# Graph attention block on eight cores: the weight product ahead of the first y product, the loads in a new order, one cast on another engine

## The edit

The weight product M is the first product on TensorE. Its extra column is split into gcn_hi and gcn_lo before y of group 0, so y of both groups has 386 columns, and row_to_all, row_sum, row_col and row_bc are gone. The loads for M are issued before those of x and gcn_w; w2T's first part is issued by ScalarE, all others by SyncE. VectorE, and no longer ScalarE, makes the high part of x of group 0. There are 12 warm-up matmuls in place of 8. z of group 0 is computed chunk by chunk into col_ps and z of group 1 into row_ps (before, the other way round). GpSimd splits w2T before gcn_w, and adds the bias to all eight tiles of x after the first attention.

```diff
@@ -14,7 +14,7 @@
 CORES = 8
 NEG = -1000000000.0
 LN_EPS = 1e-05
-WARM_UPS = 8
+WARM_UPS = 12
 def adj_resnorm_kernel(
@@ -160,8 +157,7 @@
         col_ps = ps("col_ps", [P, KC, TOK])
         row_ps = ps("row_ps", [P, TILES, 512])
         m_ps = col_ps[:, :, 0:YW]
-        z_ps = (row_ps[:, 1:TILES, :], col_ps)
-        row_bc_ps = row_ps[:, 0, 0:HID]
+        z_ps = (col_ps, row_ps[:, 1:TILES, :])
         c1_row_ps = att_ps[:].rearrange("p t n -> p (t n)")[:, 0:HID]
         c12_sum_ps = att_ps[:, TILES - 1, NODES:NODES + KC]
@@ -196,16 +192,14 @@
         gcn_hi_ready, gcn_lo_ready = sem("gcn_hi_ready"), sem("gcn_lo_ready")
         wo_hi_ready, wo_lo_ready = sem("wo_hi_ready"), sem("wo_lo_ready")
         pad_zeroed = sem("pad_zeroed")
-        row_col_ready = sem("row_col_ready")
         row_hi_ready, row_lo_ready = sem("row_hi_ready"), sem("row_lo_ready")
-        x_hi_ready = sem("x_hi_ready")
+        x_hi_ready = [sem(f"x{g}_hi_ready") for g in range(GROUPS)]
         x_lo_ready = [sem(f"x{g}_lo_ready") for g in range(GROUPS)]
         xb_ready = sem("xb_ready")
         z_done, z_ready = sem("z_done"), sem("z_ready")
         y_done, y_ready = sem("y_done"), sem("y_ready")
-        row_bc_ready, row_bc_done, row_sum_ready = sem("row_bc_ready"), sem("row_bc_done"), sem("row_sum_ready")
         row_ready = sem("row_ready")
         rel_done = sem("rel_done")
         neg_mask_ready = sem("neg_mask_ready")
@@ -281,14 +275,15 @@
         @block.sync
         def _(sp):
-            for k in range(KC):
-                sp.dma_start(gcn_sb[:, k, :], gcn_w[:, k, :]).then_inc(gcn_in[k], 16)
-                sp.dma_start(xT_sb[0][:, k, :], xT[0, :, k, :]).then_inc(x0_in[k], 16)
             sp.dma_start(w2e_emb_sb[:], w2e_emb).then_inc(w2e_emb_in, 16)
             for e in range(KC):
-                sp.dma_start(w2T_sb[:, e, 0:HID], w21T[:, e, 0, :]).then_inc(w2_in[e], 16)
                 sp.dma_start(w1T_sb[:, e, :], w21T[:, e, 1, :]).then_inc(w1_in[e], 16)
+                if e >= 1:
+                    sp.dma_start(w2T_sb[:, e, 0:HID], w21T[:, e, 0, :]).then_inc(w2_in[e], 16)
             sp.dma_start(w1e_emb_sb[:], w1e_emb).then_inc(w1e_emb_in, 16)
+            for k in range(KC):
+                sp.dma_start(xT_sb[0][:, k, :], xT[0, :, k, :]).then_inc(x0_in[k], 16)
+                sp.dma_start(gcn_sb[:, k, :], gcn_w[:, k, :]).then_inc(gcn_in[k], 16)
             sp.dma_start(w2n_sb, w2n).then_inc(w2n_in, 16)
             sp.dma_start(xT_sb[1][:], xT[1]).then_inc(x1_in, 16)
             sp.dma_start(adj_sb[:].rearrange("p g t n -> p g (t n)"),
@@ -332,19 +327,18 @@
                                     pattern=[[-1, P]], channel_multiplier=1).then_inc(consts_ready, 1)
             nc.gpsimd.memset(attn[:], 0.0).then_inc(attn_zeroed, 1)
             nc.gpsimd.memset(attnT[:], 0.0).then_inc(first_attnT_zeroed, 1)
+            for e in range(KC):
+                pool.wait_ge(w2_hi_ready, e + 1)
+                nc.gpsimd.tensor_tensor(w2T_lo[:, e, :], w2T_sb[:, e, :], w2T_hi[:, e, :].bitcast(F32),
+                                        ALU.subtract).then_inc(w2_lo_ready, 1)
             for k in range(KC):
                 pool.wait_ge(gcn_hi_ready, k + 1)
                 nc.gpsimd.tensor_tensor(gcn_lo[:, k, 0:HID], gcn_sb[:, k, :], gcn_hi[:, k, 0:HID].bitcast(F32),
                                         ALU.subtract).then_inc(gcn_lo_ready, 1)
-            for e in range(KC):
-                pool.wait_ge(w2_hi_ready, e + 1)
-                nc.gpsimd.tensor_tensor(w2T_lo[:, e, :], w2T_sb[:, e, :], w2T_hi[:, e, :].bitcast(F32),
-                                        ALU.subtract).then_inc(w2_lo_ready, 1)
             for c in range(KC):
-                pool.wait_ge(x_hi_ready, KC + c + 1)
+                pool.wait_ge(x_hi_ready[1], c + 1)
                 nc.gpsimd.tensor_tensor(xT_lo[1][:, c, :], xT_sb[1][:, c, :], xT_hi[1][:, c, :].bitcast(F32),
                                         ALU.subtract).then_inc(x_lo_ready[1], 1)
             pool.wait_ge(wo_hi_ready, 1)
@@ -355,15 +349,11 @@
             def bias_tile(g, t):
                 nc.gpsimd.tensor_tensor(xb[g][:, t, :], xb[g][:, t, :], wo_b_sb[:], ALU.add).then_inc(xb_ready, 1)
-            for t in range(TILES):
-                pool.wait_ge(row_sum_ready, t + 1)
-                bias_tile(0, t)
             pool.wait_ge(attn_ready, 2)
-            pool.wait_ge(xn_in[1], 16)
-            for t in range(TILES):
-                bias_tile(1, t)
+            for g in range(GROUPS):
+                pool.wait_ge(xn_in[g], 16)
+                for t in range(TILES):
+                    bias_tile(g, t)
             for n in range(GROUPS * TILES):
                 t = n % TILES
                 pool.wait_ge(var_ready, n + 1)
@@ -388,6 +378,7 @@
         @block.scalar
         def _(act):
+            act.dma_start(w2T_sb[:, 0, 0:HID], w21T[:, 0, 0, :]).then_inc(w2_in[0], 16)
             act.wait_ge(ones_ready, 1)
             nc.scalar.activation(act_warm[:], ones[:, 0:1], ACT.Exp).then_inc(act_warmed, 1)
@@ -397,27 +388,21 @@
             def y_tile(g, t):
                 act.wait_ge(y_done, TILES * g + t + 1)
-                columns = HID if g == 0 else YW
-                nc.scalar.activation(y_sb[g][:, t, 0:columns], row_ps[:, t, 0:columns], ACT.Identity).then_inc(y_ready, 1)
+                nc.scalar.activation(y_sb[g][:, t, :], row_ps[:, t, 0:YW], ACT.Identity).then_inc(y_ready, 1)
+            for e in range(KC):
+                w1_part(e)
             for k in range(KC):
                 act.wait_ge(gcn_in[k], 16)
                 nc.scalar.activation(gcn_hi[:, k, 0:HID], gcn_sb[:, k, :], ACT.Identity).then_inc(gcn_hi_ready, 1)
-                act.wait_ge(x0_in[k], 16)
-                nc.scalar.activation(xT_hi[0][:, k, :], xT_sb[0][:, k, :], ACT.Identity).then_inc(x_hi_ready, 1)
-            w1_part(0)
-            w1_part(1)
-            y_tile(0, 0)
-            y_tile(0, 1)
-            w1_part(2)
-            y_tile(0, 2)
-            y_tile(0, 3)
+            act.wait_ge(row_lo_ready, 1)
             for c in range(KC):
-                act.wait_ge(m_ps_done, c + 1)
                 nc.scalar.activation(m_hi[:, c, :], m_ps[:, c, 0:HID], ACT.Identity).then_inc(m_hi_ready, 1)
             act.wait_ge(x1_in, 16)
             for c in range(KC):
-                nc.scalar.activation(xT_hi[1][:, c, :], xT_sb[1][:, c, :], ACT.Identity).then_inc(x_hi_ready, 1)
+                nc.scalar.activation(xT_hi[1][:, c, :], xT_sb[1][:, c, :], ACT.Identity).then_inc(x_hi_ready[1], 1)
+            for t in range(TILES):
+                y_tile(0, t)
             act.wait_ge(wo_in, 16)
             nc.scalar.activation(wo_hi[:], wo_sb[:], ACT.Identity).then_inc(wo_hi_ready, 1)
@@ -504,11 +489,6 @@
             nc.vector.memset(ones[:], 1.0).then_inc(ones_ready, 1)
             for padded in (w2T_sb[:], gcn_hi[:].bitcast(F32), gcn_lo[:].bitcast(F32)):
                 nc.vector.memset(padded[:, :, HID + 1:YW], 0.0).then_inc(pad_zeroed, 1)
-            for k in range(KC):
-                dve.wait_ge(x_hi_ready, k + 1)
-                nc.vector.tensor_tensor(xT_lo[0][:, k, :], xT_sb[0][:, k, :], xT_hi[0][:, k, :].bitcast(F32),
-                                        ALU.subtract).then_inc(x_lo_ready[0], 1)
             dve.wait_ge(w2e_emb_in, 16)
             for c in range(KC):
                 nc.vector.scalar_tensor_tensor(out=products[:, c * DEP:(c + 1) * DEP], in0=w2e_emb_sb[:, c, :], scalar=1.0,
@@ -525,19 +505,32 @@
                                         ALU.subtract).then_inc(w1_lo_ready, 1)
             dve.wait_ge(w1e_emb_in, 16)
             nc.vector.tensor_copy(emb1[:], w1e_emb_sb[:, HID:HID + 1].to_broadcast([DEP, P])).then_inc(emb1_ready, 1)
+            def x0_high(k):
+                dve.wait_ge(x0_in[k], 16)
+                nc.vector.tensor_copy(xT_hi[0][:, k, :], xT_sb[0][:, k, :]).then_inc(x_hi_ready[0], 1)
+            def x0_low(k):
+                dve.wait_ge(x_hi_ready[0], k + 1)
+                nc.vector.tensor_tensor(xT_lo[0][:, k, :], xT_sb[0][:, k, :], xT_hi[0][:, k, :].bitcast(F32),
+                                        ALU.subtract).then_inc(x_lo_ready[0], 1)
+            x0_high(0)
+            dve.wait_ge(m_ps_done, KC)
+            nc.vector.tensor_copy(gcn_hi[:, :, HID:HID + 1], m_ps[:, :, HID:HID + 1]).then_inc(row_hi_ready, 1)
+            dve.wait_ge(row_hi_ready, 1)
+            nc.vector.tensor_tensor(gcn_lo[:, :, HID:HID + 1], m_ps[:, :, HID:HID + 1],
+                                    gcn_hi[:, :, HID:HID + 1].bitcast(F32), ALU.subtract).then_inc(row_lo_ready, 1)
+            x0_low(0)
+            for k in range(1, KC):
+                x0_high(k)
+                x0_low(k)
             for c in range(KC):
                 dve.wait_ge(m_hi_ready, c + 1)
                 nc.vector.tensor_tensor(m_lo[:, c, :], m_ps[:, c, 0:HID], m_hi[:, c, :].bitcast(F32),
```

(80 more changed lines are left out.)

## What the kernel has to compute

```python
adj = dep_type_matrix != 0
dep_emb = dep_emb_table[dep_type_matrix]
hi_t = einsum('bid,de->bie', h, W1_w[:HID])[:, :, None, :] + einsum('bijd,de->bije', dep_emb, W1_w[HID:]) + W1_b
hj_t = einsum('bjd,de->bje', h, W2_w[:HID])[:, None, :, :] + einsum('bijd,de->bije', dep_emb, W2_w[HID:]) + W2_b
relevance = sum(hi_t * hj_t, axis=-1)
A = softmax(where(adj, relevance, -1e9), axis=2)
h_syn = relu(einsum('bij,bjd->bid', A, h) @ gcn_w + gcn_b)      # 1 layer
out = layernorm(h + h_syn @ Wo_w + Wo_b)
```

## The kernel as it stood

| | |
|---|---|
| median of 3 runs | 73.25 us (72.59 to 77.62) |
| the profiled execution: time, span of the slowest core | 73.38 us, 70.8 us |
| TensorE busy | 58.8 us (83%) |
| VectorE, ScalarE, GpSimd busy | 43.4, 31.2, 28.8 us |
| DMA | 8.47 MB, mean 120 GB/s |
| chain that ended last | TensorE 54%, DMA 13%, VectorE 7%, ScalarE 4%, GpSimd 3% |
| TensorE busy in 5 to 15, 20 to 27, 31 to 57 us | 8.38 of 10, 7.00 of 7, 26.00 of 26 us |

### One profiled run, no edit

How to read it: one execution, slowest core, us unless ns; L and a number is a source line. 1 busy time by engine, 2 the same in 40 slices (tenths; PEclk the granted TensorE clock), 3 DMA queues, 4 the chain that set the end, 5 groups by cost and what they waited for, 6 DMA issues and landing times.

```text
span 70.8 us, 1159 instructions; the slowest of 8 cores (69.1 to 70.8 us)
## 1 busy us (share of the span) xinstructions
PE 58.8 (83%) x401; PEld 53.2 (75%) x401; DVE 43.4 (61%) x121; ACT 31.2 (44%) x64; POOL 28.8 (41%) x41
## 2 busy tenths in 40 slices
PE   4979399979899999869999999999999999970000
PEld 4959199955878889458889999899999999960000
DVE  1003058559299974999379238368997796988400
ACT  5350660267396309420654368222512689074000
POOL 5350450455019995991019900000007550476100
PEclk9999999999999999999999999999999999999855
DMA  0898999999999972000000000000000001715630
GB/s 0 245 114 212 277 275 240 316 362 341 324 311 293 170 258 104 0 5 0 0 0 9 0 0 0 0 0 0 5 9 0 0 0 45 288 40 192 234 100 13
DMA packets 4390, 8.47 MB, mean 120 GB/s; under 512 B 605, under 2 KB 3358, under 8 KB 4382
## 3 DMA queue, kind: packets, MB, share of 16 engines
q1 hardware_dynamic: 4382, 8.36, 39.9%
HBM read 6.79 MB, written 1.57 MB: 118 GB/s over the span
## 4 chain that ended last, share of the span: by engine, by line
PE 54%; DMA 13%; DVE 7%; SPq 6%; ACT 4%; issue 4%; POOL 3%; POOLq 0%
DMA w1T_sb<-in_w21T_dram 13%; PE col_ps L915 8%; PE row_ps L791 6%; PE row_ps L792 6%; PE row_ps L793 6%; PE att_ps L902 4%; PE col_ps L791 3%; DVE products L564 3%; PE row_ps L860 3%; PE row_ps L855 3%; PE row_ps L856 3%; PE col_ps L793 3%; PE col_ps L792 3%; ACT normed L459 2%; DVE w1T_lo L524 2%
## 5 line engine op out<-in xcount | busy, mean ns | idle before, releaser
L373 POOL TENSOR_TENSOR rstd<-var_eps,minus_half 128x1 f32<-128x1 f32 x8 | 4.6, 583 | 17.5 <-DVE var_eps L668 17.5
L356 POOL TENSOR_TENSOR xb<-xb,wo_b_sb 128x384 f32<-128x384 f32 x8 | 7.8, 1013 | 5.6 <-DVE attn L588 4.8
L509 DVE TENSOR_TENSOR xT_lo<-xT_sb,xT_hi 128x512 fp32r<-128x512 f32 x3 | 2.2, 729 | 8.0 <-ACT xT_hi L407 8.0
L915 PE MATMUL col_ps<-attnT,y_sb 128*128 128x128 f32 x48 | 5.7, 275 | 0.0
L915 PEld LDWEIGHTS col_ps<-attnT,y_sb 128*128 128x128 f32 x48 | 5.6, 192 | 0.0
L450 ACT ACTIVATE h_sb<-col_ps,gcn_b_sb 128x512 f32<-128x512 f32 x6 | 4.1, 688 | 3.1 <-PE col_ps L915 3.1
L434 ACT ACTIVATE expd<-masked,neg_max 128x64 f32<-128x64 f32 x8 | 2.7, 337 | 6.2 <-DVE neg_max L577 6.2
L653 DVE TENSOR_TENSOR res<-row_ps,xb 128x384 f32<-128x384 f32 x8 | 4.4, 554 | 1.5 <-PE row_ps L793 0.8
L348 POOL TENSOR_TENSOR xT_lo<-xT_sb,xT_hi 128x512 fp32r<-128x512 f32 x3 | 3.8, 1293 | 3.4 <-ACT xT_hi L420 3.4
L401 ACT ACTIVATE y_sb<-row_ps 128x384 f32<-128x384 f32 (+1 forms) x8 | 3.7, 490 | 3.4 <-PE row_ps L793 3.4
L459 ACT ACTIVATE normed<-res,shift,rstd 128x384 f32<-128x384 f32 x6 | 4.0, 702 | 2.5 <-POOL shift L378 2.5
(11 more groups left out here) (122 smaller groups left out, 164.2 us busy)
## 6 DMA issues: line engine op xcount, KB each, us to landing
xb<-in_xn_dram SPq DMA_DIRECT2D x2, 768.0 KB, 13.7
out_dram<-normed SPq DMA_DIRECT2D x8, 192.0 KB, 2.1
xT_sb<-in_xT_dram SPq DMA_DIRECT2D x3, 256.0 KB, 6.1
xT_sb<-in_xT_dram SPq DMA_DIRECT2D x1, 768.0 KB, 10.3
gcn_sb<-in_gcn_w_dram SPq DMA_DIRECT2D x3, 192.0 KB, 5.5
w2T_sb<-in_w21T_dram SPq DMA_DIRECT2D x3, 192.0 KB, 8.9
w1T_sb<-in_w21T_dram SPq DMA_DIRECT2D x3, 192.0 KB, 8.6
normed<-in_w2n_dram SPq DMA_DIRECT2D x1, 576.0 KB, 8.8
```

Source lines behind the costliest of these rows:

```text
L356: nc.gpsimd.tensor_tensor(xb[g][:, t, :], xb[g][:, t, :], wo_b_sb[:], ALU.add).then_inc(xb_ready, 1)
L373: nc.gpsimd.tensor_tensor(rstd[:, t:t + 1], var_eps[:, t:t + 1], minus_half[:, t:t + 1], ALU.pow).then_inc(rstd_ready, 1)
L915: mm = nc.tensor.matmul(col_ps[:, c, o], y_sb[g][:, t, c * P:(c + 1) * P], attnT[:, o], start=True, stop=True)
```

## Measured

The edit saved 1.4% of the run time.

| | before | after |
|---|---|---|
| median | 73.25 us (26 runs) | 71.97 us (26 runs, 71.44 to 72.84) |
| ratio after / before | | 0.9864, interval 0.9836 to 0.9892 |
| profiled execution: time, span of the slowest core | 73.38, 70.8 us | 72.01, 69.9 us |
| TensorE busy | 58.8 us (83%) | 59.3 us (85%) |

The change makes the kernel 1.4% faster, about 1.0 us by the ratio. (Now and then an execution of a kernel here takes some 5 us more, on a die with a lower clock; the ratios leave such executions out.)

What follows compares the result with a forecast made beforehand. Loads were taken to set the pace until about 20 us, then TensorE. M ending near 12.7 and y starting near 13.9 put relevance at 29.3, not 31.02: about 1.7 us gained, 0.1 taken off, giving 71.6 us (70.3 to 73.2).

Steps and rivals of the forecast that it cites:

- the last operand of M: Loads at the front: the first 1.3 MB still lands near 9.6 us, the last piece of w2T near 9.5.
- M's end: TensorE front: after w2T's high part (0.4), low part (1.0) and nine matmuls (1.7), M ends near 12.7 us.
- the split of the column: Between M and y: splitting the extra column into gcn_hi and gcn_lo takes 1.2 us for both operations.
- y: TensorE, group 0: starts near 13.9 us, 36 matmuls at 0.18 take 6.4 us, with no waiting from there.
- the start of the comparison: Group 0's relevance starts at 29.3 us and not at 31.02, a gain of about 1.7 us.
- second count: Front, seen otherwise: moving y and M costs about 1.5 us; broadcast (0.7), the 0.85 wait and waits around M go.
- the wait at 27 to 31 us: TensorE's wait of 0.85 us there, caused by VectorE's row sums, goes away.
- the rest passes it on: Behind group 0's relevance TensorE is full until 57 us in the same order, so the gain should reach the end.
- The feared fall of the clock: Clock falls in M and y, adding some 3 us, time about 74.9; slower by over 2% given 0.08.
- The eight bias additions in a row: GpSimd's bias additions may slow VectorE beside them and give back a few tenths; 0.1 us taken off.

## Afterwards

### Why the time fell by 1.4%, and where the prediction was right or wrong

The forecast was 71.6 us (70.3 to 73.2), with the greatest chance (0.54) on a gain of over 2%. Measured are 71.97 us and a ratio of 0.9864: the time was in the range, and the gain, 1.0 us for a forecast 1.7, on the other side of 2%.

**The main cause.** Two things of opposite sign, both of them shown by runs. Group 0's side path for the extra column (broadcasting it on TensorE, four row sums on VectorE) is gone: with that path alone left out and the old order kept, the kernel took 70.77 us beside 72.45, 1.6 to 1.7 us less, and the stretch from the end of the weight product M to group 0's relevance shrank from 11.23 to 9.64 us on the mean core (the mean over the eight cores of an execution). The new order of products and loads gives half of it back: the changed kernel without the extra column in group 0 took 71.61 us on the same chip as the 70.77 of the old order without the side path, 0.84 us more (ratios to the kernel before 0.9886 and 0.9774, with intervals that do not overlap). In the traces, M ends 5.81 us earlier (13.15 for 18.96), but y, which used to run under the loads, now stands whole behind M: 16.22 less 9.64 is 6.58 us. 1.59 - (6.58 - 5.81) = 0.82 us is what the mean core gains; the ratio says 1.0, and the sum is good to some 0.4 us, as M's end varies between executions. What is shown of the new order is the price of all of it together, with the cast on VectorE and the other small edits.

**Right: the last operand of M.** The prediction said that the first 1.3 MB would land near 9.5 to 9.6 us whatever they hold. The cast of w2T's last part started at 9.58. With the old order of loads and the new one of products the kernel took 78.32 us, so the two orders only work together.

**Somewhat too early: M's end.** 12.7 us were forecast (the terms given add up to 12.6), 13.06 came. The low part of w2T on GpSimd took 1.25 us for the 1.0 read before: it began at 10.02 us, while VectorE was in a subtraction of its own (9.85 to 10.40). In the kernel before GpSimd began first, 0.02 us ahead of VectorE, took 1.02 us, and VectorE's subtraction took 1.41 for 0.55. Likewise the subtraction of x on VectorE takes 1.25 us here beside GpSimd and 0.69 at other times. The Trainium skill, in "SBUF — State Buffer", section "Who interferes with whom", says that a VectorE instruction with two SBUF inputs contends with a GpSimd instruction that reads SBUF. The trace agrees with it: these operations have two such inputs and GpSimd is at work beside them, but no run here took GpSimd away.

**Wrong size, too high: the split of the column.** 1.2 us were set for it; it took two operations of 0.16 us, and y started 0.66 us behind M. Without the column y started 0.35 us behind M, but then took 6.77 us up to z in place of 6.53, as it met the low parts of x, which VectorE makes behind the column's split in both kernels. The relevance followed M after 16.17 us in place of 16.22, so the column in y cost the mean core next to nothing. The 1.22 us in the profile before was the time of one 128x3 operation beside a busy GpSimd, not of the operation.

**Wrong size, too low: y.** 6.4 us were set, about 6.9 passed on the slowest core (13.72 to 20.6), mostly as the second four matmuls waited for the low part of x's first chunk and started 1.12 us behind the first, where 0.7 is the usual distance. The prediction had said that TensorE would not wait there. The errors of 0.4 (M's end), -0.5 (the split) and 0.5 us (y) leave about 0.4 with the rounding: relevance started at 29.66, forecast 29.3. That the sum came so close is in part luck, as the split was too dear by what y was too cheap.

**The step that failed: the start of the comparison.** The sum for after was built from landings and durations that are ordinary, and subtracted from 31.02 us, the relevance of the slowest core of one execution. On the mean core it started at 30.19. That core's M ended 0.75 us later than the mean one's (19.71 for 18.96). Against the mean the same sum gives 0.9 us, against the slowest 1.7, and this made a gain of over 2% look likely. The term that it made too large is how much earlier M ends: 7.0 us by the forecast (19.71 less 12.7), 5.81 on the mean core.

The prediction's second count shows the same error from another side. It had 0.7 us for the broadcast and 0.85 for the wait; of the 1.7 us this leaves some 0.15 for the new order, as a small gain, after the 1.5 us that it named as the cost of moving y. Measured, the new order costs 0.84 us.

A slow core is not a trait of the kernel before: there the relevance started within 1.52 us on the eight cores, after the change within 0.66. But in the three further executions with the old order it was 0.83 to 1.00 us, and in two with the new order 0.84 and 0.89. So the 1.52 was mostly that one execution's, and the change did not draw the cores together in a way that these traces show.

**Half right: the wait at 27 to 31 us.** The prediction took TensorE's 0.85 us there as a gain to be had. With VectorE's two reductions moved ahead of the row sums, which takes out this wait alone, the kernel took 72.59 us beside 72.64: the relevance started 0.92 us earlier and the first attention product did not, because VectorE had the row sums and the two operations on the row term still to do and was the longer chain. The wait was worth its time only because the sums went with it.

**Right: the rest passes it on, the clock holds.** From the relevance to the first attention product it is 9.03 us before and 9.02 after, from there to the last norm 26.35 and 26.36. The feared fall of the clock did not come: 1.00 in 5 to 15 us on all eight cores, with TensorE busy 8.02 to 9.11 of 10 us. It came near. With 8 warm-ups in place of 12 seven cores kept 1.00, but on one, where TensorE had stood 1.43 us before M and then again for 0.21, the granted clock was 0.57 in 7.5 to 11.5 us; it cost nothing that can be seen, as M's end hung on its last load. And with the old loads TensorE idled 6.17 us and M's first matmuls ran at 0.50. The Trainium skill puts it so in "TensorE: Matmul & The Clock Gate", section "What's actually happening": "the default state is throttled, and activity releases the throttle." The trace with the old loads agrees, with 0.50 in 10 to 15 us, after the idle stretch, and 0.91 again in 15 to 20 us, once TensorE worked.

**The eight bias additions in a row** were given 0.1 us and cost none: the stretch behind the first attention product kept its 26.35 us. VectorE's split of h beside them took up to three times as long (1.24 for 0.42 us):

Timeline before, then after, of the same two operations.

```profile
41.79 0.43 DVE L622 CAST h_hi<-h_sb 128x512 fp32r<-128x512 f32 x1 [2.28 <-ACT h_sb L450]
42.25 0.69 DVE L626 TENSOR_TENSOR h_lo<-h_sb,h_hi 128x512 fp32r<-128x512 f32 x1
42.86 0.42 DVE L622 CAST h_hi<-h_sb 128x512 fp32r<-128x512 f32 x1
```

```profile
40.43 0.55 DVE L602 CAST h_hi<-h_sb 128x512 fp32r<-128x512 f32 x1 [2.09 <-ACT h_sb L435]
41.01 1.38 DVE L606 TENSOR_TENSOR h_lo<-h_sb,h_hi 128x512 fp32r<-128x512 f32 x1
42.30 1.24 DVE L602 CAST h_hi<-h_sb 128x512 fp32r<-128x512 f32 x1
```

The third low part is done at 45.57 us, and TensorE starts the product that reads it at 46.19: there were 2.6 us between the two (44.94 to 47.56) and are 0.6.

**Open.** That ScalarE issues one load, and that VectorE casts x, was not tried by itself; by the wait in y the cast on VectorE may hold part of the 0.84 us. Whether the 0.84 us of the new order could be had back was not tried either.

### What to carry to other kernels

Work that ran under the loads cost this kernel next to nothing, and swapping two products there is a trade: count what the one leaves (here 6.6 us) against what the other's end comes forward (5.8 us), on its own, before adding what else the swap allows. A wait seen on the busiest engine is only worth its length if the engine it waits for has nothing else to do for the next stage: follow the work behind the wait to the next meeting point. And when a sum is compared with a trace, compare with the mean of the cores as well as with the slowest of one execution; here that was 0.8 us beside a gain of 1.0. A second execution is worth having too: M's end moved by up to 0.5 us between executions of kernels that share the old order.

### What the runs showed of the hardware

An elementwise operation of two inputs on 128x512 elements takes VectorE 0.69 us, and up to 1.66 while GpSimd subtracts beside it; one on 128x256 takes 0.43, and up to 1.19. Tiny operations are hit harder. One on 128x4 took 2.21 us after the change, and 0.22 later in the same trace. It ended at 25.87 us, 0.03 behind GpSimd's subtraction of 2.68:

```profile
23.16 2.68 POOL L345 TENSOR_TENSOR wo_lo<-wo_sb,wo_hi 128x1152 fp32r<-128x1152 f32 x1
...
23.66 2.21 DVE L588 TENSOR_SCALAR row_term<-y_sb,c1c 128x4 f32<-128x4 f32 x1
```

A 128x3 operation took 0.16 us with an input in PSUM and GpSimd at work as well, and 1.22 us before with its inputs in SBUF.

TensorE's clock held at 1.00 through a stretch in which it was busy 7.26 of 10 us, in pieces. It fell to 0.50 after one idle stretch of 6.17 us, and once, on one core of eight, with no idle stretch longer than 1.43 us since the warm-ups.
